# A graph-attention edge loop: VectorE's operations on two edge tiles at a time, with query expansions in two pairs of adjacent PSUM banks

## What was changed

The eight PSUM banks are allocated as four twins of two adjacent banks. Expanded queries go to two twins, each holding two tiles, instead of three single banks. One VectorE operation multiplies two tiles, one sums two tiles' heads, and one weights the two tiles that VectorE has (now tiles 2 and 3, before 2 and 4). Semaphores count pairs in place of tiles. The two transposes, the cross product and the small sums share the last two banks. The order of the work in TensorE's and VectorE's plans is new.

```diff
-        bank = [ctx.enter_context(nc.psum_tensor(f"bank{i}", [P, 512], f32)) for i in range(8)]
+        twin = [ctx.enter_context(nc.psum_tensor(f"twin{i}", [P, 1024], f32)) for i in range(4)]
+        bank = [twin[i // 2][:, (i % 2) * 512:(i % 2 + 1) * 512] for i in range(8)]
...
-            prod = three("prod", [P, DM])
+            prod = [sb(f"prod{n}", [P, 2 * DM], f32, st) for n in range(2)]
...
-            CROSS, TURNS, EXPANDED, SUMS, SMALL = bank[0], bank[1], (bank[2], bank[3], bank[6]), bank[4:6], bank[7]
+            EXPANDED, SUMS = twin[0:2], bank[4:6]
+            CROSS, BACK, TURNS, SMALL = bank[6][:, 0:P], bank[6][:, P:P + GT * H], bank[7][0:GT * H, 0:P], bank[7][:, P:P + 2 * H]
...
-            DVE_TILES, ACT_TILES = (2, 4), (0, 1, 3, 5, 6, 7)
+            DVE_TILES, ACT_TILES = (2, 3), (0, 1, 4, 5, 6, 7)
...
-                    def expand_queries(c, n):
-                        cols = slice(n * P, (n + 1) * P)
-                        if n == 0:
+                    def expand_queries(c, q):
+                        if q == 0:
                             pe.wait_ge(expand_ready, c.s + 1)
                             pe.sem_inc(pe_turn, 1)
                             pe.wait_ge(q_in[c.slot], c.landed)
                             pe.sem_inc(pe_turn, 1)
-                        if c.past(1) or n >= NX:
-                            pe.wait_ge(prod_done, c.tiles(n + 1 - NX))
+                        if c.past(1) or q >= 2:
+                            pe.wait_ge(prod_done, c.pairs(q - 1))
                             pe.sem_inc(pe_turn, 1)
-                        room = EXPANDED[(c.slot * GT + n) % NX]
-                        pe.matmul(room[:, :], expand[c.half][:, cols], q_pair[c.slot][:, 0:DM], start=True, stop=False)
-                        pe.matmul(room[:, :], expand[c.half][:, cols], q_pair[c.slot][:, DM:2 * DM], start=False,
-                                  stop=True).then_inc(expanded, 1)
+                        for n in (2 * q, 2 * q + 1):
+                            room, cols = EXPANDED[q % 2][:, (n % 2) * DM:(n % 2 + 1) * DM], slice(n * P, (n + 1) * P)
+                            pe.matmul(room, expand[c.half][:, cols], q_pair[c.slot][:, 0:DM], start=True, stop=False)
+                            last = pe.matmul(room, expand[c.half][:, cols], q_pair[c.slot][:, DM:2 * DM], start=False,
+                                             stop=True)
+                        last.then_inc(expanded, 1)
...
-                        plan = "e6 x3 x4 B e7 O x5 x6 Z b0 x7 b1 b2 b3 n0 b4 n1 b5 n2 T"
+                        plan = "e4 e5 B e6 e7 O x2 Z x3 b0 b1 b2 n0 b3 n1 T"
...
-                        v.tensor_tensor(out=prod[(c.slot * GT + n) % 3][:, :], in0=kv[c.slot][:, n, 0:DM],
-                                        in1=EXPANDED[(c.slot * GT + n) % NX][:, :], op=ALU.mult).then_inc(prod_done, 1)
+                        v.tensor_tensor(out=prod[q % 2][:, :].rearrange("p (t d) -> p t d", t=2),
+                                        in0=kv[c.slot][:, 2 * q:2 * q + 2, 0:DM],
+                                        in1=EXPANDED[q % 2][:, :].rearrange("p (t d) -> p t d", t=2),
+                                        op=ALU.mult).then_inc(prod_done, 1)
...
-                        v.tensor_reduce(out=score[c.slot][:, n, :], in_=heads(prod[(c.slot * GT + n) % 3][:, :]),
+                        v.tensor_reduce(out=score[c.slot][:, 2 * q:2 * q + 2, :],
+                                        in_=prod[q % 2][:, :].rearrange("p (t h d) -> p t h d", t=2, h=H),
                                         axis=AX.X, op=ALU.add).then_inc(score_done, 1)
...
-                        v.tensor_tensor(out=heads(wv[n][:, :]), in0=heads(kv[b.slot][:, n, DM:2 * DM]),
-                                        in1=zm[b.slot][:, n, 0:H].unsqueeze(2).to_broadcast([P, H, DK]),
+                        v.tensor_tensor(out=wv_dve_tiles[:, :, :].rearrange("p t (h d) -> p t h d", h=H),
+                                        in0=kv[b.slot][:, first:end, DM:2 * DM].rearrange("p t (h d) -> p t h d", h=H),
+                                        in1=zm[b.slot][:, first:end, 0:H].unsqueeze(3).to_broadcast([P, end - first, H, DK]),
                                         op=ALU.mult).then_inc(wv_dve, 1)
...
-                        plan = "p0 p1 scans r0 subtract p2 r1 p3 r2 picks p4 r3 w2 expand p5 r4 w4 p6 r5 own p7 r6 r7"
+                        plan = "p0 scans r0 subtract picks p1 r1 weigh expand p2 r2 own p3 r3"
```

More of the change, by code:

```diff
@@ L856, in build @@
             three = lambda name, shape, dt=f32: [sb(f"{name}{i}", shape, dt, st) for i in range(NSLOT)]
+            DVE_TILES, ACT_TILES = (2, 3), (0, 1, 4, 5, 6, 7)
+            NA = len(ACT_TILES)
             kv = three("kv", [P, GT, 2 * DM])
@@ L870, in build @@
             pick = [sb(f"pick{h}", [P, GT, P], f32, st) for h in range(2)]
-            wv = [sb(f"wv{n}", [P, DM], f32, st) for n in range(GT)]
+            wv_dve_tiles = sb("wv_dve_tiles", [P, len(DVE_TILES), DM], f32, st)
+            wv = [wv_dve_tiles[:, DVE_TILES.index(n), :] if n in DVE_TILES else sb(f"wv{n}", [P, DM], f32, st)
+                  for n in range(GT)]
             part_sb = three("part_sb", [P, W])
-            CROSS, TURNS, EXPANDED, SUMS, SMALL = bank[0], bank[1], (bank[2], bank[3], bank[6]), bank[4:6], bank[7]
-            NX = len(EXPANDED)
+            EXPANDED, SUMS = twin[0:2], bank[4:6]
+            CROSS, BACK, TURNS, SMALL = bank[6][:, 0:P], bank[6][:, P:P + GT * H], bank[7][0:GT * H, 0:P], bank[7][:, P:P + 2 * H]
+            PAIRS = GT // 2
             kv_in = [[sem(f"kv_in{i}_{n}") for n in range(GT)] for i in range(NSLOT)]
@@ L886, in build @@
             sums_done, zsum_done, part_ready, pe_turn = sem("sums_done"), sem("zsum_done"), sem("part_ready"), sem("pe_turn")
-            DVE_TILES, ACT_TILES = (2, 4), (0, 1, 3, 5, 6, 7)
-            ND, NA = len(DVE_TILES), len(ACT_TILES)
             AHEAD, BEHIND = 2, 2
@@ L915, in tiles, with pairs @@
                     return self.s * GT + n
+                def pairs(self, n):
+                    return self.s * PAIRS + n
             def run_steps(eng, one):
@@ L964, in gather_queries @@
                         if a.past(NSLOT):
-                            g.wait_ge(expanded, a.tiles(-(NSLOT - 1) * GT))
+                            g.wait_ge(expanded, a.pairs(-(NSLOT - 1) * PAIRS))
                             g.sem_inc(issue, 1)
@@ L976, in gather @@
                             if n == 0:
-                                g.wait_ge(prod_done, past * GT)
+                                g.wait_ge(prod_done, past * PAIRS)
                                 g.sem_inc(issue, 1)
-                                g.wait_ge(wv_dve, past * ND)
+                                g.wait_ge(wv_dve, past)
                                 g.sem_inc(issue, 1)
@@ L1014, in copy_indices @@
                         if a.past(NSLOT):
-                            act.wait_ge(prod_done, a.tiles(-(NSLOT - 1) * GT))
+                            act.wait_ge(prod_done, a.pairs(-(NSLOT - 1) * PAIRS))
                         act.activation(idx[a.slot][:, :].unsqueeze(1), group_nodes[:, ds(a.s, 1), :],
@@ L1034, in exps @@
                             act.wait_ge(cross_done, b.s - (NSLOT - 1))
-                            act.wait_ge(wv_dve, (b.s - (NSLOT - 1)) * ND)
+                            act.wait_ge(wv_dve, b.s - (NSLOT - 1))
                         act.activation(zm[b.slot][:, :, 0:H], below_peak[b.slot][:, :, :], ACT.Exp).then_inc(z_ready, 1)
@@ L1043, in evacuate @@
                         act.wait_ge(zsum_done, e.s + 1)
-                        act.activation(part_sb[e.slot][:, DM:W], SMALL[:, 0:2 * H], ACT.Copy).then_inc(part_ready, 1)
+                        act.activation(part_sb[e.slot][:, DM:W], SMALL[:, :], ACT.Copy).then_inc(part_ready, 1)
                     def step(i, k):
@@ L1072, in expand_queries @@
                             pe.sem_inc(pe_turn, 1)
-                        if c.past(1) or n >= NX:
-                            pe.wait_ge(prod_done, c.tiles(n + 1 - NX))
+                        if c.past(1) or q >= 2:
+                            pe.wait_ge(prod_done, c.pairs(q - 1))
                             pe.sem_inc(pe_turn, 1)
-                        room = EXPANDED[(c.slot * GT + n) % NX]
-                        pe.matmul(room[:, :], expand[c.half][:, cols], q_pair[c.slot][:, 0:DM], start=True, stop=False)
-                        pe.matmul(room[:, :], expand[c.half][:, cols], q_pair[c.slot][:, DM:2 * DM], start=False,
-                                  stop=True).then_inc(expanded, 1)
+                        for n in (2 * q, 2 * q + 1):
[4 more added lines that the diff above has]
+                        last.then_inc(expanded, 1)
                     def turn_scores(b):
-                        pe.wait_ge(score_done, b.tiles(GT))
+                        pe.wait_ge(score_done, b.pairs(PAIRS))
```

(59 more changed lines are left out.)

## What the kernel has to compute

```python
q, k, v = (h @ W for W in (Wq, Wk, Wv))                  # each [N, 8, 64]
e = einsum('ehd,ehd->eh', k[src], q[dst]) / 8.0          # a score for each edge and head
m = segment_max(e, dst)
ex = exp(e - m[dst])
z = segment_sum(ex, dst)
a = segment_sum((ex / z[dst])[:, :, None] * v[src], dst).reshape(N, 512)
x1 = layernorm(h + a @ Wo, ln1_g, ln1_b)
y = layernorm(x1 + relu(x1 @ W1 + b1) @ W2 + b2, ln2_g, ln2_b)
out = layernorm(h + y)
```

## Where the time went without the edit

| | |
|---|---|
| median of the runs | 2619.72 us |
| the profiled execution's own time | 2621.47 us |
| span of the trace | 2619.4 us |
| PE busy | 2239.9 us (86%) |
| VectorE (DVE) busy | 2288.5 us (87%) |
| ScalarE (ACT) busy | 1665.6 us (64%) |
| GpSimd (POOL) busy | 1528.2 us (58%) |
| product, L1162, 840 operations | 563.3 us, mean 679 ns |
| reduction, L1176, 840 operations | 557.9 us, mean 674 ns |
| VectorE's weighting, L1232, 210 operations | 142.9 us, mean 681 ns |
| ScalarE's weighting, L1027, 5040 operations | 1225.3 us, mean 337 ns |

### Its profile

How to read it: one execution, slowest core, us unless ns; L and a number is a source line. 1 busy time by engine, 2 the same in 40 slices (tenths; PEclk the granted TensorE clock), 3 DMA queues, 4 the chain that set the end, 5 groups by cost and what they waited for, 6 DMA issues and landing times. The chain is left out here.

```text
span 2619.4 us, 42838 instructions
## 1 busy us (share of the span) xinstructions
PE 2239.9 (86%) x7863; PEld 1290.4 (49%) x7863; DVE 2288.5 (87%) x5037; ACT 1665.6 (64%) x6103; POOL 1528.2 (58%) x1612
## 2 busy tenths in 40 slices
PE   3999999599999999999999999999984587777775
PEld 2887888444444444444444444444442344444443
DVE  6998777599999999999999999999984598988887
ACT  1333333189898989999989899989990133333333
POOL 2111111376667666766666766767630488888886
PEclk9999999799999999999999999999996699999999
DMA  5545555599999999999999999999963333333332
GB/s 141 190 176 186 186 190 193 185 392 366 358 355 366 354 353 352 354 369 357 356 356 353 367 354 353 363 356 362 358 226 84 105 119 122 120 120 119 120 118 80
DMA packets 250504, 676.62 MB, mean 258 GB/s; under 512 B 36808, under 2 KB 66805, under 8 KB 250379
## 3 DMA queue, kind: packets, MB, share of 16 engines
q0 software_dynamic: 145488, 498.99, 52.1%
q1 hardware_dynamic: 104891, 176.50, 20.0%
HBM read 590.23 MB, written 111.37 MB: 268 GB/s over the span
## 5 line engine op out<-in xcount | busy, mean ns | idle before, releaser
L1027 ACT ACTIVATE wv<-kv,zm 128x64 f32<-128x64 f32 x5040 | 1225.3, 337 | 11.6
L986 POOL DMA_INDIRECT kv<-kv_rows,idx x840 | 884.3, 1053 | 401.2 <-issue 224.9
L1106 PE MATMUL bank<-wv,pick 128*128 128x512 f32 x1680 | 870.5, 615 | 36.2 <-ACT wv L1027 33.9
L1077 PE MATMUL bank<-q_pair,expand 128*128 128x512 f32 x840 | 549.6, 654 | 84.1 <-DVE prod L1162 57.2
L1162 DVE TENSOR_TENSOR prod<-kv,bank 128x512 f32<-128x512 f32 x840 | 563.3, 679 | 17.1 <-DMA kv<-kv_rows,idx 11.0
L1176 DVE TENSOR_REDUCE score<-prod 128x8 f32<-128x512 f32 x840 | 557.9, 674 | 0.0
L1106 PEld LDWEIGHTS bank<-wv,pick 128*128 128x128 f32 x1680 | 276.3, 189 | 255.2 <-ACT wv L1027 164.3
L1078 PE MATMUL bank<-q_pair,expand 128*128 128x512 f32 x840 | 333.2, 397 | 0.0
L1077 PEld LDWEIGHTS bank<-q_pair,expand 128*128 128x128 f32 x840 | 159.4, 190 | 275.4 <-issue 263.6
L563 POOL DMA_INDIRECT row_of<-starts_rows,tile_i x49 | 49.1, 1001 | 403.5 <-DVE tile_f L484 403.5
L1078 PEld LDWEIGHTS bank<-q_pair,expand 128*128 128x128 f32 x840 | 160.9, 192 | 120.5 <-issue 111.5
(11 more groups left out here) (224 smaller groups left out, 3355.5 us busy)
## 6 DMA issues: line engine op xcount, KB each, us to landing
parts<-part_sb SPq DMA_DIRECT2D x105, 264.0 KB, 6.1
kv_rows<-kv_out SPq DMA_DIRECT2D x49, 512.0 KB, 2.6
q_pairs<-q_split SPq DMA_DIRECT2D x49, 512.0 KB, 3.8
key_b<-key_rows SPq DMA_DIRECT2D x105, 128.0 KB, 7.7
kv<-kv_rows,idx POOLq DMA_INDIRECT x840, 6.6
xt<-in_x_dram SPq DMA_DIRECT2D x49, 256.0 KB, 3.7
q_rows<-q_out SPq DMA_DIRECT2D x49, 256.0 KB, 2.5
x_one<-in_x_dram SPq DMA_DIRECT2D x49, 256.0 KB, 2.9
```

What stands on the lines that cost most here:

```text
L986: g.indirect_dma_start(out=kv[a.slot][:, n, :], out_offset=None, in_=kv_rows[:, :], in_offset=bass.IndirectOffsetOnAxis(ap=idx[a.slot][:, ...
L1027: last = act.activation(wv[n][:, cols], kv[b.slot][:, n, DM + h * DK:DM + (h + 1) * DK], ACT.Copy, scale=zm[b.slot][:, n, h:h + 1])
L1077: pe.matmul(room[:, :], expand[c.half][:, cols], q_pair[c.slot][:, 0:DM], start=True, stop=False)
L1106: pe.matmul(SUMS[b.half][:, :], pick[b.half][:, n, :], wv[n][:, :], start=n == 0, stop=n == GT - 1).then_inc(sums_done, 1)
```

## Forecast, written ahead of the run

The prediction took PE's ring to bound the changed kernel at 13.05 us per group, against 13.5 before. 105 groups x 0.45 = 47 us off 2619.7 gave 2572 us, range 2540 to 2604.

## On the chip

The edit saved 1.6% of the run time.

| | before | after |
|---|---|---|
| median, 20 runs each | 2620.28 us | 2577.84 us |
| ratio, with its 95% interval | | 0.9844 [0.9823, 0.9864] |
| edge stage, first to last exponential | 1425.1 us | 1382.3 us |
| mean group (104 steps) | 13.70 us | 13.29 us |
| most frequent group | 13.51 us | 12.61 us |

The kernel is 42 us faster, and the edge stage is 42.8 us shorter, so all of it lies there. Some executions of most kernels take about 37 us longer at a lower mean clock, among them the traced ones of the changed kernel and of the experiments with a product moved and with lighter gathers (granted clock 0.92 to 0.93 in 2100 to 2500 us, where before it was 1.00; the edge stage is as in the others), so traces are compared by stage, and the times are medians of all executions but for the lighter gathers, where three of four were of this kind.

A forecast was written before the change was run, and what follows sets the result against it.

The forecast's parts named there:

- VectorE leads, and stands still 0.54 us for the transpose: Edge stage before the change: VectorE, busy 102.01 of 108 us, leads, stopping 0.54 us per group for the peaks' transpose.
- Each operation of 512 elements carries 0.07 us of its own, nine fewer save 0.6 us: VectorE, edge stage: 512-element operations carry 0.07 us each of their own; nine fewer per group save 0.6 us.
- The 0.1 us for a reduction right behind its product: VectorE, three of four pairs: the reduction waits for its product's end, about 0.1 us each, adding 0.3 us per group.
- VectorE alone needs 12.7 us per group, ScalarE 12.6: Edge stage after the change: VectorE 13.5 - 0.6 - 0.54 + 0.3 = 12.7 us per group; ScalarE 13.5 - 0.9 = 12.6.
- PE's ring then holds the group at 12.8 to 13.3 us: After the change: PE's sums, expansions and transposes, with ScalarE's part and the subtraction, make a group 12.8 to 13.3 us.
- a sum at 1.04 us: PE, edge stage: each sum was taken as 1.04 us or a little less, five of them in the ring.
- my 13.05: Edge stage after the change: the group length in us taken from within 12.8 to 13.3 us.
- 13.5 us for all 105 groups: Edge stage before the change: 105 groups, one every 13.5 us, about 1418 us of the 2619.7.
- 0.45: Edge stage: the forecast saving in us per group; 105 x 0.45 = 47 us in all.

## Afterwards

### Why the prediction was right in its time and wrong in its cause

**The main cause.** The change made the kernel 42 us faster (2620.3 to 2577.8 us) because its new TensorE (PE) plan takes work out of the stretch ahead of the scores' transpose; wider VectorE operations are not needed for a gain of this size. The pace was set by a ring, a chain of work and waits from one group's exponential to the next group's. Before, most groups took 13.51 us: 4.90 us from the exponential to ScalarE's second weighted tile, 5.98 us on PE up to the scores' transpose (five sums, three tiles' expansions, and a wait for ScalarE's third tile), 2.63 us to the next exponential. In the changed kernel the middle part is 4.77 us, with three sums, four tiles' expansions and no wait for the third tile, and the ring no longer sets the pace. With the kernel before and nothing changed but one sum moved behind that transpose, and the next one behind the peaks' transpose, the time was 2581.6 us against 2623.4 us, ratio 0.9823 [0.9731, 0.9915]: as much as the whole change, with 512-element operations and the expanded queries in three single banks.

**"VectorE leads, and stands still 0.54 us for the transpose": wrong.** This step failed first. VectorE was the busiest engine (102.01 of 108 us), but PE's ring set the pace. The peaks were ready at 1226.78 us and PE, busy with expansions that stood ahead in its plan, turned them back at 1227.58. With a product put into VectorE's stop and nothing else changed, the kernel took 2620.6 us (ratio 1.0001), and 60.2 us of waiting showed up ahead of the scans, where there had been 53.5 us ahead of the subtraction.

**"Each operation of 512 elements carries 0.07 us of its own, nine fewer save 0.6 us": right in size.** With the wide operations cut in two again the group went from 12.61 to 13.26 us, 0.65 us. The 0.1 us for a reduction right behind its product was right as well: 1.24 us from start to start, 1.13 us where the next operation is independent.

**"VectorE alone needs 12.7 us per group, ScalarE 12.6": right.** Both come to 12.61 us in groups in which neither stands still.

**"PE's ring then holds the group at 12.8 to 13.3 us": wrong.** I applied that ring to the kernel after the change, where such groups ran at 12.61 us and PE turned the scores 0.6 us before VectorE came to them, and not to the kernel before, where it was the limit. I also counted a sum at 1.04 us, the length of its row; in the changed kernel three sums of this stretch took 2.19 us from their starts to the starts of what followed, 0.73 us each. The mean of 13.29 us fell near my 13.05 for two other reasons that the prediction did not name, so that the forecast time came out near the measured one was luck:

- *Gathers arrive late.* At 12.6 us a group, the gathers of keys and values landed after 12.1 us instead of 6.6, and VectorE waited 38.6 us for them from 530 to 1910 us, where before it waited for none. With rows of 3.5 KB instead of 4 KB these waits were gone, the 89 groups that are not at the end of a turn went from 12.97 to 12.62 us, and the edge stage became 33.7 us shorter. About 89 x 0.35 = 31 us of the possible gain went here.
- *The end of a turn of the loop.* There ScalarE stands still for 2.4 to 3.0 us (1.6 to 2.6 before). Before, ScalarE had 0.9 us per group to spare, which hid part of it. After, it ties with VectorE and the group takes 15.2 us, 2.6 us above 12.61, where before it took 14.9, 1.4 above 13.51. So these 15 groups gained nothing, while the other 89 went from 13.50 to 12.97 us.

The stop, before and after:

```profile
1256.69 0.21 ACT L1016 ACTIVATE idx<-group_nodes 128x9 int32 x1 [2.47 <-DVE prod L1162]
```

```profile
1235.44 0.21 ACT L1024 ACTIVATE idx<-group_nodes 128x9 int32 x1 [2.97 <-issue]
```

The first line names VectorE's product, but the last product that ScalarE needs there, the eighth of the group before, had ended at 1250.6 us, 6 us earlier; the second names nothing. With 12 groups per turn of the loop instead of six it jumped back 6 times instead of 15, six long groups were left, and the kernel took 2563.6 us. The Trainium skill, "Runtime: NRT & Kernel Launch", section "Instruction fetch mechanics", says that a taken branch whose target lies outside the engine's small instruction window must fetch the target before it goes on. That the stops come once per turn agrees with it, and so does the queue that brings instructions. An 8 KB packet of this queue starts between 1233.6 and 1233.7 us, in the stop that ends at 1235.44; the queue's line in that tenth of a microsecond (packets, MB, share of 16 engines):

```profile
q14 instruction: 1, 0.01, 19.3%
```

In all 66 stops of five traces (the kernel before, the changed one, one sum moved, single operations, 12 groups per turn) the stop ends 1.79 to 1.87 us after such a packet starts, also in those that last only 1.6 us. So the stops very likely are waits for instructions; no run took the fetch away to prove it.

**The baseline.** I took 13.5 us for all 105 groups; the mean was 13.70, as the long groups were not in my sum. The saving per group was 0.41 us where I said 0.45.

**What the wide operations were worth.** In the new order they bring 15 of the 42 us (2592.6 with single operations, 2577.8 with wide ones; 25 us of the edge stage between the two traced executions). But that order had first cost as much: with single operations it runs at 13.26 us a group, while the kernel before with one sum and one product moved, single operations and three single banks, runs at 12.82 and took 2578.0 us. Which part of the order costs this (pairs of banks, reductions right behind their products) was not tried by itself. Three kernels (one sum moved; one sum and one product moved; the changed one) have most frequent groups of 12.99, 12.82 and 12.61 us, and yet in each the 15 groups at a turn's end average 15.2 us and the other 89 between 12.96 and 12.98. In the changed kernel the gathers keep the 89 above 12.61, as the lighter rows show. With one sum and one product moved VectorE waited only 2.3 us for gathers, and 39.4 us for expanded queries; what made those late is open.

**Left open.** Why the stop grows when the loop's body doubles; and whether bytes or packets make the gathers late.

### What to carry to other kernels

A wait on a short operation of an in-order engine may be that engine's lateness: look at what it ran between the moment the data was ready and the operation, then close the ring in numbers (4.90 + 5.98 + 2.63 = 13.51) before giving the busiest engine the blame. Moving a sum that no one waits for behind a transpose that everyone waits for was worth as much as rewriting the operations. Before costing a floor, look at two engines beyond it: here the gathers (landing 6.6 us, then 12.1) and the group at the end of each turn of the loop (15.2 us) were next in line, and both were visible ahead: the DMA share was already 0.98, and the long groups stood in the trace.

### What the runs showed of the hardware

- The product reads a two-bank operand of 1024 elements in 1.21 us, as long as the reduction that reads SBUF (1.22 us).
- ScalarE stopped for 2.4 to 3.0 us at each turn of the changed kernel's loop with 6 groups in its body (1.6 to 2.6 us before the change, where it had time to spare), and each stop ended 1.79 to 1.87 us after an 8 KB packet of the instruction queue started; with 12 groups VectorE stopped too, for 4.75 us at the turn shown.
- Gathers of 512 KB landed in 6.6 us at a mean of 357 GB/s (1000 to 1800 us, before) and in 12.2 us at 368 GB/s (after): 3% more traffic, nearly twice the landing.
